# Expert blocks of a two-layer model: down products in three bf16 passes, router values in PSUM, low parts of weights made without waits on TensorE's steps

### Which function is being tuned?

```python
scores = jax.nn.softmax(x @ gate_w.T, axis=-1)
_, topk_idx = jax.lax.top_k(scores, 2)
topk_w = jnp.take_along_axis(scores, topk_idx, axis=-1)
topk_w = topk_w / (topk_w.sum(axis=-1, keepdims=True) + 1e-08)
combine = jnp.zeros((T, E)).at[jnp.arange(T)[:, None], topk_idx].add(topk_w)
# _swiglu_all: g = x gw^T, u = x uw^T, (silu(g) * u) dw^T for each expert; x: [T,192], inner width 768
routed_out = jnp.einsum('teh,te->th', _swiglu_all(x, routed_gate, routed_up, routed_down), combine)
shared_out = _swiglu_all(x, shared_gate, shared_up, shared_down).sum(axis=1) / 2
out = shared_out + routed_out
```

### What was edited?

It acts in the first expert stage alone (`gated`). `halved` now holds for the 13 blocks too: their hidden values are split by ScalarE (bf16 copy) and VectorE (rest) as in the last dense set, their down products are three bf16 matmuls for each chunk, and `low` covers their down weights. GpSimd's wait for `h_ready` before `low` is dropped there, and three sets in place of two (`LOW_AHEAD`) are made during attention. Several small tiles of the router move to unused columns of PSUM bank 7, some of its operations are split or doubled so that an operand lies in PSUM. The branches for `not gated` are not taken, since `halved` is false there.

```diff
--- before.py
+++ after.py
@@ -894,7 +894,16 @@
     def halved(self, w):
-        return self.gated and self.dense(w) and w > 0
+        return self.gated and w > 0
+
+    def nth_halved(self, n):
+
+        w, _ = self.steps[n]
+        return sum(1 for x, _ in self.steps[0:n] if self.halved(x)) if self.halved(w) else None
+
+    def halved_sets(self, w):
+
+        return sum(1 for x in range(w + 1) if self.halved(x))
     def ready_block(self, n):
@@ -996,21 +1005,34 @@
         self.n_cols = n_cols
         self.layer = "1" if on_softmax else "2"
         self.first_routed = 0 if on_softmax else 1
-        self.lg, self.pr, self.key, self.cand, self.rank, self.qs, self.place = (
-            k.sb(ctx, tag + n, [TP, NTILE, NE]) for n in ("lg", "pr", "key", "cand", "rank", "qs", "place"))
+        self.psum_at = (NTILE + 1) * NE
+
+        def near(name, shape):
+
+            return self.in_psum(shape) if on_softmax else k.sb(ctx, tag + name, shape)
+
+        self.lg, self.key, self.cand, self.rank, self.place = (k.sb(ctx, tag + n, [TP, NTILE, NE]) for n in ("lg", "key", "cand", "rank", "place"))
+        self.pr, self.qs = (near(n, [TP, NTILE, NE]) for n in ("pr", "qs"))
+        if on_softmax:
+            self.placed, self.routed_cw = (self.in_psum([TP, NTILE, NE]) for _ in range(2))
+            self.blocks_s = k.sb(ctx, tag + "blocks_s", [128, NE])
+            self.off_s = k.sb(ctx, tag + "off_s", [TP, NTILE, NOVER])
         self.sel = k.sb(ctx, tag + "sel", [TP, NTILE, NE], BF16)
         self.oh = k.sb(ctx, tag + "oh", [TP, 2, NTILE, NE])
         self.mix = k.sb(ctx, tag + "mix", [TP, 2, NTILE, NE])
         self.r1 = k.sb(ctx, tag + "r1", [TP, 8, NTILE])
-        self.slot = k.sb(ctx, tag + "slot", [TP, 2, NTILE])
+        self.slot = near("slot", [TP, 2, NTILE])
         self.slot_i = k.sb(ctx, tag + "slot_i", [TP, 2, NTILE], I32)
         self.share = k.sb(ctx, tag + "share", [TP, 2, NTILE])
-        self.off, self.inside = (k.sb(ctx, tag + n, [TP, 2, NTILE, NOVER]) for n in ("off", "inside"))
-        self.qo = k.sb(ctx, tag + "qo", [TP, NTILE, NOVER])
+        self.off = near("off", [TP, 2, NTILE, NOVER])
+        self.inside = k.sb(ctx, tag + "inside", [TP, 2, NTILE, NOVER])
+        self.qo = near("qo", [TP, NTILE, NOVER])
         self.late = k.sb(ctx, tag + "late", [TP, NTILE, NOVER - 1])
-        self.more, self.blocks, self.ends, self.shift_by = (k.sb(ctx, tag + n, [128, NE]) for n in ("more", "blocks", "ends", "shift_by"))
+        self.more = k.sb(ctx, tag + "more", [128, NE])
+        self.blocks, self.ends, self.shift_by = (near(n, [128, NE]) for n in ("blocks", "ends", "shift_by"))
         self.before = k.sb(ctx, tag + "before", [128, NOVER, NE])
-        self.owner = k.sb(ctx, tag + "owner", [128, NOVER])
+        self.owner = near("owner", [128, NOVER])
+        self.total_cw = near("total_cw", [TP, NTILE])
         self.owner_i = k.sb(ctx, tag + "owner_i", [128, NOVER], I32)
         self.hot = k.sb(ctx, tag + "hot", [TP, 2, NTILE, CAP], BF16)
         self.l_mm = k.sem(ctx, tag + "l_mm")
@@ -1037,6 +1059,17 @@
     BANK = 7
+    def in_psum(self, shape):
+
+        at = self.psum_at
+        self.psum_at += int(np.prod(shape[1:]))
+        flat = self.k.PS[0:shape[0], self.BANK, at:self.psum_at]
+        if len(shape) == 2:
+            return flat
+        if len(shape) == 3:
+            return flat.rearrange("p (a b) -> p a b", b=shape[2])
+        return flat.rearrange("p (a b c) -> p a b c", b=shape[2], c=shape[3])
+
     def over(self, n):
         return self.r1[:, n, :].unsqueeze(2).to_broadcast([TP, NTILE, NE])
@@ -1167,10 +1200,13 @@
         pr, r1 = self.pr, self.r1
         v.wait_ge(self.exp_ready, 1)
         self.after(v, v.tensor_tensor(pr[:, :, :], pr[:, :, :], self.sel[:, :, :], ALU.mult))
-        self.after(v, v.tensor_reduce(r1[:, 5, :], pr[:, :, :], X, ALU.add))
+        total = self.total_cw
+        self.after(v, v.tensor_reduce(total[:, :], pr[:, :, :], X, ALU.add))
         if self.on_softmax:
-            self.after(v, v.tensor_scalar(r1[:, 5, :], r1[:, 5, :], 1e-8, None, ALU.add))
-        self.after(v, v.reciprocal(r1[:, 6, :], r1[:, 5, :]))
+            self.after(v, v.tensor_scalar(total[:, :], total[:, :], 1e-8, None, ALU.add))
+        self.after(v, v.reciprocal(r1[:, 6, :], total[:, :]))
+        if self.on_softmax:
+            v.tensor_tensor(self.routed_cw[:, :, :], pr[:, :, :], self.over(6), ALU.mult)
         self.after(v, v.tensor_tensor(self.cwv[:, :, 0:NE], pr[:, :, :], self.over(6), ALU.mult))
         if self.b2 is not None:
             v.sem_inc(self.cw_ready, 1)
@@ -1197,6 +1233,8 @@
         total = self.k.PS[:, self.BANK, NTILE * NE:(NTILE + 1) * NE]
         self.after(v, v.tensor_scalar(self.more[:, :], total, CAP + 0.5, None, ALU.is_gt))
         self.after(v, v.scalar_tensor_tensor(self.blocks[:, :], total, 2 * CAP + 0.5, self.more[:, :], ALU.is_gt, ALU.add))
+        if self.on_softmax:
+            v.scalar_tensor_tensor(self.blocks_s[:, :], total, 2 * CAP + 0.5, self.more[:, :], ALU.is_gt, ALU.add)
         if self.first_routed:
             self.after(v, v.tensor_tensor(self.blocks[:, :], self.blocks[:, :], self.fixed("routed", 128), ALU.mult))
         self.after(v, v.tensor_tensor_scan(self.ends[:, :], self.fixed("ones", 128)[:, 0:NE], self.blocks[:, :], 0.0, ALU.mult, ALU.add))
@@ -1212,20 +1250,24 @@
         row = lambda t: t.unsqueeze(1).to_broadcast([TP, NTILE, NE])
         both = lambda t: t.unsqueeze(1).to_broadcast([TP, 2, NTILE, NE])
         shift_by = self.shift_by[0:TP, :]
-        self.after(v, v.tensor_tensor(shift_by, self.ends[0:TP, :], self.blocks[0:TP, :], ALU.subtract))
+        blocks, placed = (self.blocks_s, self.placed) if self.on_softmax else (self.blocks, place)
+        self.after(v, v.tensor_tensor(shift_by, self.ends[0:TP, :], blocks[0:TP, :], ALU.subtract))
         self.after(v, v.scalar_tensor_tensor(shift_by, shift_by, float(CAP), self.fixed("past"), ALU.mult, ALU.add))
         self.after(v, v.tensor_scalar(place[:, :, :], self.earlier(), CAP - 0.5, None, ALU.is_gt))
         self.after(v, v.tensor_tensor(place[:, :, :], place[:, :, :], row(shift_by), ALU.mult))
-        self.after(v, v.tensor_tensor(place[:, :, :], place[:, :, :], self.earlier(), ALU.add))
-        self.after(v, v.tensor_tensor(place[:, :, :], place[:, :, :], row(self.fixed("first")), ALU.add))
-        self.after(v, v.tensor_tensor(mix[:, :, :, :], self.oh[:, :, :, :], both(place[:, :, :]), ALU.mult))
+        self.after(v, v.tensor_tensor(placed[:, :, :], place[:, :, :], self.earlier(), ALU.add))
+        self.after(v, v.tensor_tensor(placed[:, :, :], placed[:, :, :], row(self.fixed("first")), ALU.add))
+        self.after(v, v.tensor_tensor(mix[:, :, :, :], self.oh[:, :, :, :], both(placed[:, :, :]), ALU.mult))
         self.after(v, v.tensor_reduce(self.slot[:, :, :], mix[:, :, :, :], X, ALU.add))
         v.tensor_scalar(self.slot_i[:, :, :], self.slot[:, :, :], n_rows - 1.0, None, ALU.min).then_inc(self.slot_ready, 1)
     def shares(self, v, n_rows, n_late):
         place, mix = self.place, self.mix
-        self.after(v, v.tensor_tensor(place[:, :, :], self.cwv[:, :, 0:NE], self.fixed("routed").unsqueeze(1).to_broadcast([TP, NTILE, NE]), ALU.mult))
+        if self.on_softmax:
+            place = self.routed_cw
+        else:
+            self.after(v, v.tensor_tensor(place[:, :, :], self.cwv[:, :, 0:NE], self.fixed("routed").unsqueeze(1).to_broadcast([TP, NTILE, NE]), ALU.mult))
         self.after(v, v.tensor_tensor(mix[:, :, :, :], self.oh[:, :, :, :],
                                       place[:, :, :].unsqueeze(1).to_broadcast([TP, 2, NTILE, NE]), ALU.mult))
         self.after(v, v.tensor_reduce(self.share[:, :, :], mix[:, :, :, :], X, ALU.add))
@@ -1244,6 +1286,11 @@
         self.after(v, ins)
         self.after(v, v.tensor_scalar(inside[:, :, :, :], off[:, :, :, :], -0.5, None, ALU.is_gt))
         self.after(v, v.scalar_tensor_tensor(inside[:, :, :, :], off[:, :, :, :], CAP - 0.5, inside[:, :, :, :], ALU.is_lt, ALU.mult))
+        if self.on_softmax:
+            v.scalar_tensor_tensor(self.off_s[:, :, :], off[:, 1, :, :], -AWAY, inside[:, 1, :, :], ALU.add, ALU.mult)
+            self.after(v, v.scalar_tensor_tensor(off[:, 0, :, :], off[:, 0, :, :], -AWAY, inside[:, 0, :, :], ALU.add, ALU.mult))
+            self.after(v, v.tensor_tensor(self.qo[:, :, :], off[:, 0, :, :], self.off_s[:, :, :], ALU.add))
+            return
         self.after(v, v.scalar_tensor_tensor(off[:, :, :, :], off[:, :, :, :], -AWAY, inside[:, :, :, :], ALU.add, ALU.mult))
         self.after(v, v.tensor_tensor(self.qo[:, :, :], off[:, 0, :, :], off[:, 1, :, :], ALU.add))
@@ -1333,6 +1380,7 @@
         h_ready = k.sem(ctx, tag + "h_ready")
         hf_ready = k.sem(ctx, tag + "hf_ready")
         hi_ready = k.sem(ctx, tag + "hi_ready")
+        lo_ready = k.sem(ctx, tag + "lo_ready")
         down_mm = k.sem(ctx, tag + "down_mm")
```

(38 more changed lines are left out.)

### What does the profiler show before the change?

One profiled execution on the slowest core, in us unless ns is written; L12 is line 12 of the kernel. 1 busy time (PEld: TensorE's weight loads), 2 busy tenths in 40 slices (PEclk: granted clock), 3 DMA queues, 4 the chain that ended last, 5 costly groups with the idle time before them and its releaser, 6 DMA issues. The chain is left out here.

```text
span 419.3 us, 9294 instructions; the slowest of 8 cores (413.8 to 419.3 us)
## 1 busy us (share of the span) xinstructions
PE 381.0 (91%) x3535; PEld 302.2 (72%) x3535; DVE 268.6 (64%) x626; ACT 231.6 (55%) x583; POOL 164.5 (39%) x133
## 2 busy tenths in 40 slices
PE   0748999899999999999999999999899998999995
PEld 0635688568998889867665656569867967889994
DVE  3578875663764653146779999959568476954413
ACT  1565565526555456233689686755255554866740
POOL 4000450236588787243129121330014414576451
PEclk9986999899999999999999999999999999999998
DMA  7930999995888883011403000000079920287011
GB/s 172 234 96 3 311 318 330 331 331 204 302 268 297 323 281 117 19 31 40 149 0 78 1 2 0 2 0 2 0 176 318 344 96 0 70 268 273 27 40 54
DMA packets 14863, 61.89 MB, mean 148 GB/s; under 512 B 4059, under 2 KB 8348, under 8 KB 10596
## 3 DMA queue, kind: packets, MB, share of 16 engines
q1 hardware_dynamic: 11764, 45.23, 34.1%
q0 software_dynamic: 2784, 15.92, 11.3%
q10 hardware_dynamic: 272, 0.16, 0.1%
HBM read 58.95 MB, written 2.29 MB: 146 GB/s over the span
## 5 line engine op out<-in xcount | busy, mean ns | idle before, releaser
L973 POOL TENSOR_TENSOR ex_f<-ex_f 128x768 bf16<-128x768 f32 (+3 forms) x57 | 95.9, 1707 | 52.2 <-DMA ex_f<-ex_w_dram 20.8
L1528 PE MATMUL PS<-ex_f,ex_hid 128*124 128x192 f32 x300 | 57.7, 336 | 0.0
L1528 PEld LDWEIGHTS PS<-ex_f,ex_hid 128*124 128x124 f32 x300 | 47.7, 186 | 3.6 <-issue 1.0
L1755 DVE TENSOR_TENSOR ex_hid<-ex_sg,PS 128x372 f32<-128x372 f32 x32 | 17.3, 540 | 43.4 <-ACT ex_sg L1624 43.2
L1624 ACT ACTIVATE ex_sg<-PS 128x372 f32<-128x372 f32 x38 | 18.3, 481 | 39.2 <-PE PS L1476 39.2
L1464 PE MATMUL PS<-ex_xg,ex_f 128*128 128x124 bf16 x228 | 39.6, 217 | 0.0
L1465 PE MATMUL PS<-ex_xg,ex_f 128*128 128x124 bf16 x228 | 39.6, 219 | 0.0
L1466 PE MATMUL PS<-ex_xg,ex_f 128*128 128x124 bf16 x228 | 39.4, 215 | 0.0
L62 PE MATMUL PS<-ident 128*128 128x256 bf16 x203 | 27.4, 281 | 3.7 <-PEq L541 1.7
L552 POOL MEMSET at_qT<- 64x372 f32 x2 | 0.8, 403 | 67.3 <-issue 67.3
L1607 ACT ACTIVATE ex_xg<-PS 64x124 bf16<-64x124 f32 x100 | 26.6, 266 | 0.9
(11 more groups left out here) (391 smaller groups left out, 973.5 us busy)
## 6 DMA issues: line engine op xcount, KB each, us to landing
ex_f<-ex_w_dram SPq DMA_DIRECT2D x10, 1728.0 KB, 14.5
ex_f<-ex_w_dram SPq DMA_DIRECT2D x8, 1155.0 KB, 22.1
mm_wr<-mm_wr_dram SPq DMA_DIRECT2D x1, 2304.0 KB, 39.7
mm_wr<-emb_dram SPq DMA_DIRECT2D x6, 352.0 KB, 13.2
mm_wi<-mm_wi_dram SPq DMA_DIRECT2D x2, 1024.0 KB, 43.8
ex_returned<-ex_y SPq DMA_DIRECT2D x21, 93.0 KB
mm_wo<-mm_wo_dram SPq DMA_DIRECT2D x1, 1728.0 KB, 43.8
mm_wg<-mm_wg_dram SPq DMA_DIRECT2D x2, 768.0 KB, 32.1
```

The lines of the kernel that those rows point to most:

```text
L973: return e.tensor_tensor(self.rest_of(w, cols), self.f[:, w % self.slots, cols], self.high(w, cols), ALU.subtract)
L1528: ins = pe.matmul(to, hid[:, r, part, t], weight(c), start=begin, stop=end)
L1755: v.tensor_tensor(hid[:, n % NB, 0, 0:wide], sg[:, n % 2, 0:wide], k.PS[:, b, 0:wide], ALU.mult).then_inc(h_ready, 1)
```

### How fast was the old version?

| what | before |
|---|---|
| time, median of 3 runs | 421.88 us (420.19 to 426.06) |
| profiled execution | 421.71 us, span 419.3 us on its slowest core |
| granted TensorE clock, mean | 0.978 to 0.983 of full on all cores |
| busy in the span | PE 91%, DVE 64%, ACT 55%, POOL 39% |
| stretch 112 to 122 us, in the block sets | PE 10.00 of 10.00 us, DVE 7.58, ACT 5.39, POOL 6.51; DMA 322 GB/s |
| start of block sets 3, 4 and 5 on TensorE | 108.47, 114.49, 120.50 us |
| one-hot rows on VectorE (L1192), mean | 1376 ns from `qs` (x6), 2415 ns from `qo` (x5) |

### What happened to the run time?

About level: a run takes 0.47% less time than it did.

| what | before | after |
|---|---|---|
| ratio of times, 95% interval | 1 | 0.9953 (0.993 to 0.9976) |
| profiled execution, span of its slowest core | 419.3 us | 418.2 us |
| first expert stage, mean of 8 cores | 104.0 us | 102.2 us |
| second expert stage up to its return, mean of 8 cores | 55.0 us | 55.7 us |

A forecast was written before the change was run, and what follows sets the result against it. TensorE sets the pace in the expert blocks, but GpSimd and ScalarE become the pace after the change. About 2.6 us plus a few tenths for PSUM make 2.9 us: 421.9 becomes 419.0 us, range 415.0 to 422.8.

The forecast's parts named there:

- a few tenths: Router's values in PSUM take VectorE out of GpSimd's way in its one-hot rows; worth a few tenths of a us.
- the 2.6 us that I gave to the rest of the change: First expert stage: last dense set starts some 2 us earlier, last block's two down products save 0.6 us more.
- The TensorE saving: Down products of 26 block steps: nine bf16 matmuls, 0.77 us for 1.07 us; 7.8 us in all, TensorE period 5.4 us.
- GpSimd as the pace of the end: GpSimd's low parts grow from 4.2 to 6.25 us; 54 us until the last set's up-weights are ready, at 173 to 174 us.
- when that chain starts: GpSimd's indirect issue for block set 9 waits until set 3 is done on TensorE, near 119 us.
- 5.8 us a set: ScalarE's load: 1.58 us from Silu to copy end, twice a set, plus 2.6 us of gathers, results and mixer scaling.
- my sentence on how the kernel could end slower: Chain ScalarE, VectorE, ScalarE, VectorE in each step, with VectorE's router work, makes a set last 6.3 us; kernel takes 425 us.
- The last dense set, which I had starting 2 us earlier: First expert stage: the last dense set, at 175.89 us before, starts some 2 us earlier.

### Why was the prediction wrong about the source of a gain of nearly the right size?

**Main cause of the measured 2.0 us.** It is the router's values in PSUM. The kernel before with that part alone took 0.9936 of its time (0.9903 to 0.9969), the whole change 0.9953 (0.993 to 0.9976). VectorE's one-hot rows, which gather a block's tokens, had two SBUF inputs and took 1376 ns in the mean for six of the experts' first blocks (`qs`) and 2415 ns for the overflow blocks (`qo`) while GpSimd worked, 531 ns after. On each core of the kernel before TensorE waited for them three times, 1.8 us in all, and block sets 5, 7 and 9 lasted 7.01, 6.66 and 6.64 us in place of 6.01. The row that held up the gather at the end of set 5, with GpSimd's operations beside it, in the kernel before:

```profile
122.27 4.18 POOL L973 TENSOR_TENSOR ex_f<-ex_f 128x1536 bf16<-128x1536 f32 x2
123.53 3.33 DVE L1192 TENSOR_TENSOR ex_rt_hot<-routes,ex_rt_qs 124x372 bf16<-124x372 f32 x1
127.01 0.60 PE L1436 MATMUL PS<-ex_rt_hot,ex_xr 124*128 124x124 bf16 x8 [0.82 <-DVE ex_rt_hot L1192]
```

With PSUM alone those sets last 6.02, 6.01 and 6.11 us, and the first stage is 2.1 us shorter from its first gather on. I had read those grown rows and put "a few tenths" on them. That term was mis-sized by a factor of seven or so: the mean of 2415 ns held some 1.9 us of waiting, and two gathers on TensorE that lay 7.01 us apart (120.00 and 127.01 us) in place of 6.01 showed that TensorE paid for it. That the sum came near is luck: this term was some 1.8 us too small, and the 2.6 us that I gave to the rest of the change brought nothing beyond it that can be measured.

**The TensorE saving.** I forecast 0.30 us a step, 7.8 us in all, from nine passes of 0.77 us in place of 1.07 us. The nine passes took 0.82 us, so 0.25 us a step or 6.5 us in 26 steps. A set of TensorE alone lasts 5.5 us, against 6.0 before and 5.4 forecast. That saving is real: with the three passes kept, but neither the low parts of the down weights nor the split of the hidden values, the stage was 8.6 us shorter than before on the four cores that nothing else disturbed, 2.1 us of them by PSUM and 6.5 us by the passes (6.6 us on the mean of all eight).

**GpSimd as the pace of the end.** The step that low parts on GpSimd would set the end was right in mechanism and in length. I forecast 54 us from the first indirect issue near 119 us to the up weights of the last set; they took from 119.91 to 173.8 us, and TensorE started on them at 173.84 us. Without the down weights' low parts (4.2 in place of 6.24 us a set) the stage was 3.9 us shorter.

**The step that failed besides: when that chain starts.** Its first indirect issue waits until TensorE is done with block set 3. I let it move 1.5 us earlier (120.5 to 119 us), on the count that the sets ahead of it would run near 5.5 us. Counted from the stage's first gather it came after 25.9 us, against 26.2 before: 0.3 us earlier. (On the slowest core it read 119.91 us, near the forecast, and 121.10 us before; 0.9 of these 1.2 us are that this core's stage began earlier in that execution, which is luck.) Sets 1 to 4 took 23.8 us, against 23.0 before. The loop of ScalarE and VectorE did that: the split makes ScalarE wait in its order for VectorE's product, VectorE has the router's small operations in front of it, and the loop alone is 6.93 us long in the worst set. I had counted ScalarE at 5.8 us a set and left VectorE's order out of the sum, though it stood in my sentence on how the kernel could end slower. The 5.8 us did not hold either: sets 7 to 10 ran at 5.5 us with the split in them.

What that start is worth shows when it is moved. With the split left out it came after 24.7 us, the 1.5 us earlier that I had forecast; with GpSimd's waits put back, after 28.7 us. From there on the stage took 60.7 and 60.8 us, in the changed kernel 61.0. So in these three kernels the end of the stage follows GpSimd's chain, and the stage is 85.4, 89.5 and 86.9 us long as the chain starts earlier or later. The last dense set, which I had starting 2 us earlier, started 1.2 us earlier counted from the first gather.

**Interplay.** The parts do not add up. The three passes and GpSimd's freedom with the router in SBUF took 1.083 of the kernel before: GpSimd then works without a pause, and a VectorE operation with two SBUF inputs took 21.52 us. With GpSimd's waits put back, the passes and PSUM took 1.0006 of its time. So the three passes needed both other parts, and with both they brought the time of PSUM alone, no more.

**How long VectorE waits.** A row of 0.53 us took 2415 ns in the mean with `qo` in SBUF and 531 ns with it in PSUM. The Trainium skill, SBUF — State Buffer, section "Who interferes with whom", states that a VectorE instruction with two SBUF inputs contends with a GpSimd instruction that reads SBUF, and that one with at most one SBUF input outside the two-port modes does not; the traces agree. The Trainium skill, same page, section "Summary: rules for kernel authors", has the second of the two wait until the first finishes. By that rule the wait is at most one GpSimd operation, 2.76 us here. The measurement goes beyond it, and it decides: 21.52 us behind a row of GpSimd operations, and in the kernel before already the row at 123.53 us above, which began in the first of two GpSimd operations (122.27 + 4.18 = 126.45 us) and ended at 126.86 us, behind both.

**Outside the stage.** The second expert stage, which the change does not touch, took 55.7 us on the mean after and 55.0 before. On the slowest core the stretch from 340 to 345 us had a granted clock of 0.66 after and 1.00 before. Between 330 and 346 us the granted clock was below full on 7 of 8 cores after and on 1 of 8 before. The kernel with PSUM alone shows 55.7 us and 7 of 8 cores as well, the one without the split 55.0 us and 1 of 8. So the 0.7 us go with the clock; each kernel has one profiled execution, and whether the change has a part in it stays open.

### What carries over to other kernels?

- When work moves from the bound engine to others, add up each engine's work per step and also the loop through their in-order queues: an engine that waits in the middle of its list for a second one inherits all that stands in the second one's list. A ScalarE that I had counted at 5.8 us a set stood in a loop of 6.93 us in the worst set.
- A VectorE operation with two SBUF inputs whose mean grows from 0.5 to 2.4 us beside a busy GpSimd is a cost to remove by itself, by an operand in PSUM. Do that first and time it alone: here it gave as much as the whole change.
- Before an engine is freed from its waits, look for who lived in the pauses: VectorE's rows did here.
- Where one engine's chain sets the end, look for what starts it: here the stage took 61 us from the chain's start in three kernels, whose chains started 24.7 to 28.7 us into it.

### What was not expected of the hardware?

GpSimd's operations that follow on one another can shut VectorE out for far longer than one of them. One-hot rows of 0.53 us took 3.68 us behind three GpSimd operations, and 21.52 us when twelve stood ready in a row (24.80 us), ending 0.4 us behind the last. In the kernel before, GpSimd had two operations in a set and then waited or issued a load, and no row took more than 3.6 us.

VectorE is not always shut out for the whole row. In the kernel before the row at 117.25 us took 1.33 us and ended 0.4 us behind the first of two GpSimd operations, and that pair took 4.48 us in place of 4.18. The rows in block sets 4 and 6 were let in so on all eight cores, those in sets 5, 7, 8 and 9 on none; what decides it is not shown.
